# An attention and mixture-of-experts block on one core: weights laid out by chunk, rows through ScalarE's queue, outputs cleared in pieces, constant products in TensorE's waits

**Profile.** The page is one execution under the profiler, slowest core; times in us unless marked ns, Lnnn a source line. Parts: engine busy times, 40 slices in busy tenths (PEclk is TensorE's granted clock), DMA queues, the critical chain, the costliest instruction groups (busy, mean ns, idle before and its releaser), DMA issues. The chain is left out here.

```text
span 1031.8 us, 21946 instructions
## 1 busy us (share of the span) xinstructions
PE 820.5 (80%) x8135; PEld 656.7 (64%) x8135; DVE 756.3 (73%) x2031; ACT 575.4 (56%) x1777; POOL 419.1 (41%) x370
## 2 busy tenths in 40 slices
PE   3037999998999899988989998999899861078566
PEld 0036888786877778777768786877777740056354
DVE  3526777788889889889887888889788856056345
ACT  1215867775677567757765675687566720024422
POOL 1233332444734475266436544734374152015500
PEclk9569999999999999999999999999999985579889
DMA  9497000000100000000000000000000099965285
GB/s 301 137 371 241 1 13 1 23 12 7 49 21 12 7 27 2 12 5 25 12 1 6 22 12 3 4 21 2 3 24 2 2 203 234 212 168 143 68 326 219
DMA packets 69977, 76.16 MB, mean 74 GB/s; under 512 B 10771, under 2 KB 64299, under 8 KB 69872
## 3 DMA queue, kind: packets, MB, share of 16 engines
q1 hardware_dynamic: 58624, 65.43, 21.7%
q10 hardware_dynamic: 5440, 5.24, 1.5%
q0 software_dynamic: 5808, 4.09, 1.4%
HBM read 52.59 MB, written 34.66 MB: 85 GB/s over the span
## 5 line engine op out<-in xcount | busy, mean ns | idle before, releaser
L787 ACT ACTIVATE probs<-sc,neg_max 128x256 f32<-128x256 f32 x512 | 238.3, 500 | 32.6 <-DVE neg_max L907 32.6
L741 ACT ACTIVATE probs_t<-tb 128x512 f32<-128x512 f32 x256 | 140.0, 607 | 183.9 <-PE tb L1356 183.9
L650 POOL TENSOR_TENSOR rope_a<-rope_a,rope_b 128x512 f32<-128x512 f32 x80 | 103.6, 1295 | 290.0 <-DVE rope_b L895 289.2
L901 DVE TENSOR_REDUCE row_max<-sc 128x4 f32<-128x1024 f32 x128 | 155.3, 1213 | 32.1 <-PE sc L1344 31.8
L1356 PE MATMUL tb<-ident,probs 128*128 128x128 f32 x1024 | 137.6, 276 | 1.7 <-ACT probs_t L741 0.9
L1370 PE MATMUL tb<-probs_t,v 128*64 128x256 f32 x1024 | 128.0, 393 | 0.0
L1392 PE MATMUL op<-wo,heads_t 128*128 128x256 f32 x512 | 121.2, 380 | 0.8 <-DVE heads_t L930 0.8
L1356 PEld LDWEIGHTS tb<-ident,probs 128*128 128x128 f32 x1024 | 112.2, 141 | 12.5 <-issue 3.9
L787 ACT ACTIVATION_READ_ACCUMULATOR probs<-sc,neg_max 128x1 f32 x512 | 119.3, 233 | 0.0
L1344 PE MATMUL sc<-k_t,q_t 32*128 32x256 f32 x3072 | 110.7, 289 | 0.0
L1344 PEld LDWEIGHTS sc<-k_t,q_t 32*128 32x128 f32 x3072 | 97.7, 188 | 13.9 <-issue 13.9
(11 more groups left out here) (198 smaller groups left out, 1477.6 us busy)
## 6 DMA issues: line engine op xcount, KB each, us to landing
expert_rows_out<-zero SPq DMA_DIRECT2D x1, 12288.0 KB, 50.1
gathered<-expert_rows_out SPq DMA_DIRECT2D x8, 1536.0 KB, 9.2
w_gate_up<-in_w_gate SPq DMA_DIRECT2D x16, 384.0 KB, 7.1
w_gate_up<-in_w_up SPq DMA_DIRECT2D x16, 384.0 KB, 10.9
w_down<-in_w_down SPq DMA_DIRECT2D x16, 384.0 KB, 10.9
expert_rows_in<-zero SPq DMA_DIRECT2D x1, 3264.0 KB, 17.4
w_raw<-in_wqkv ACTq DMA_DIRECT2D x12, 256.0 KB, 11.7
mod_b<-modulation SPq DMA_DIRECT2D x8, 384.0 KB, 3.7
```

Source lines behind the costliest of these rows:

```text
L650: nc.gpsimd.tensor_tensor(rope_a[:, job.par], rope_a[:, job.par], rope_b[:, job.par], ALU.add).then_inc(roped, 1)
L741: nc.scalar.activation(dst, tb[bank][:, :], ACT.Copy).then_inc(drained[bank], 1)
L787: nc.scalar.activation(probs[:, par, i, h], sc[:, h, i], ACT.Exp, bias=neg_max[:, par, h, i:i + 1], accum_out=row_sum[:, par, h, i:i + 1]) ...
L901: nc.vector.tensor_reduce(row_max[:, par, heads], sc[:, heads], AX.X, ALU.max).then_inc(row_max_done, 1)
```

**Starting point.**

| what | value |
|---|---|
| time, median of 3 runs (lowest to highest) | 1029.32 us (1026.76 to 1029.41) |
| profiled execution: its own time, its span | 1033.57 us, 1031.8 us |
| busy share: PE, DVE, ACT, POOL | 80%, 73%, 56%, 41% |
| 100 to 800 us (attention): PE busy, granted clock, DMA share | 653.81 of 700 us, 0.99, 0.04 |
| 850 to 880 us (last batch's routing): granted clock | 0.50 |
| 880 to 900 us: busy time of every engine, DMA share, rate | 0.00, 1.03, 227 GB/s |
| 980 to 1000 us (gathers, then sums): DMA share, rate | 0.82, 323 GB/s |
| gate/up group of a chunk (L1645, 16 matmuls), at 938 us | 1.30 us on the chain |
| TensorE's waits in the last routing: for h, for the chosen experts | 7.7 us, 7.2 us |
| loads of w_gate, w_up and w_down, 16 each: size, us to landing | 384 KB each; 7.1, 10.9, 10.9 |

**Task.**

```python
# x: (8 batches, 256 tokens, 256); all f32
mod = (silu(c) @ wmod).reshape(8, 6, 1, 256)          # sa, ca, ga, sb, cb, gb; |ga|, |gb| >= 0.25
h = layernorm(x) * (1 + ca) + sa
x = x + ga * attention(h)       # 32 heads of 64, 8 KV heads, rope, window 128, a sink logit per head
h = layernorm(x) * (1 + cb) + sb
# 64 experts in 8 groups: sigmoid scores, 4 best groups, 6 best experts of a token
topk_w, topk_ids = grouped_topk(h @ gate_w, bias)
# each expert takes its first CAP = 48 tokens of all 2048; 256 -> 96 -> 256
buf = rows of h by expert and slot                     # (64, 48, 256)
out = (silu(buf @ w_gate) * (buf @ w_up)) @ w_down     # per expert
y = sum over the token's experts of topk_w * out
shared = (silu(h @ ws_gate) * (h @ ws_up)) @ ws_down
x = x + gb * (y + shared)
```

**Patch.** The weights come from the host as one array per chunk, partition by partition, so a chunk takes two DMAs in place of three and each partition's part is one run. The clearing of `expert_rows_out` leaves `setup` and becomes eight DMAs in the steps of batches 0 to 3. The modulation for the FFN is loaded by ScalarE's queue, and SyncE no longer waits for the shared expert of batch 6 before it loads weights. The first rows and the metadata are loaded by ScalarE's queue. In the last batch VectorE, not GpSimd, does the shared expert's activation, and TensorE multiplies the identity by itself 100 times in `end`, into a bank that nobody reads.

```diff
 def setup(...):  # SyncE
             sp.dma_start(xbuf.rearrange("(p n) m -> p n m", p=P), ...zero...).then_inc(late["zero_out"], 16)
-            sp.dma_start(ybuf.rearrange("(p n) m -> p n m", p=P),
-                         k["zero"][:, 0:M].unsqueeze(1).to_broadcast((P, B * S * K // P, M))).then_inc(late["zero_out"], 16)
 def attention(...):  # SyncE
+            def clear_outputs(piece):
+                sp.dma_start(ybuf.rearrange("(q p n) m -> q p n m", q=PIECES, p=P)[piece],
+                             k["zero"][:, 0:M].unsqueeze(1).to_broadcast((P, B * S * K // P // PIECES, M))).then_inc(late["zero_out"], 16)
             def step(n, b, l):
+                if 0 <= b < PIECES // 2 and l in (2, 6):
+                    sp.wait_ge(scores_done, n + 1)
+                    clear_outputs(2 * b + l // 4)
...
-                    if b > 1:
-                        await_read(sp, ffn_unit(b - 2, "SD"))
-                    if b > 0:
-                        load_b(b - 1)
             def end():
-                await_read(sp, ffn_unit(B - 2, "SD"))
-                load_b(B - 1)
                 sp.wait_ge(proj_done, units[NG_ALL - 3, "first"].pj + 1)
                 for a in range(w["first"]):
-                    load_gate_up(sp, t, w, a)
-                    load_down(sp, t, w, a)
+                    load_weights(sp, t, w, a)
                 sp.wait_ge(op_done, NG_ALL)
                 for a in range(w["first"], w["held"]):
-                    load_gate_up(sp, t, w, a)
-                    load_down(sp, t, w, a)
-                sp.wait_ge(meta_cleared, 1)
-                sp.wait_ge(rows_written, 1)
-                for a in range(ROWS):
-                    load_rows(sp, early, xbuf, a)
-                for q in range(2): ...  # metadata, two DMAs
+                    load_weights(sp, t, w, a)
 # GpSimd, end()
-                shared_act(B - 1)
                 fb = B - 1
                 scatter(fb, [(i, 0) for i in range(NT)])
...
+                pool.wait_ge(late["zero_out"], 16 * (1 + PIECES))
                 pool.wait_ge(scattered, 16 * (NT * K * fb + counts[0] + counts[1]))
                 pool.sem_inc(rows_written, 1)
 # ScalarE
             def step(n, b, l):
+                if b >= 0 and l == 6:
+                    if b > 0:
+                        await_read(act, ffn_unit(b - 1, "SD"))
+                    load_b(b)
             def end():
...
+                act.wait_ge(meta_cleared, 1)
+                act.wait_ge(rows_written, 1)
+                for a in range(ROWS):
+                    load_rows(act, early, xbuf, a)
+                for q in range(2): ...  # metadata, two DMAs
 # VectorE, end()
                 count_scatters()
                 sigmoid_gate(fb)
+                shared_act(dve, fb)
 # TensorE
+            def idle_products(count):
+                for i in range(count):
+                    nc.tensor.matmul(sc[:, i % R, 0, 0:P], ident[:], ident[:], start=True, stop=True, skip_group_check=True)
             def end():
+                idle_products(30)
                 turn_norm2(B - 1)
                 router(B - 1)
+                idle_products(30)
                 positions("end", B - 1)
+                idle_products(10)
                 ...  # the count of scatters
+                idle_products(10)
                 turn_shared(B - 1)
                 shared_down(B - 1)
+                idle_products(20)
 # weights
-def load_gate_up(sp, t, w, a): ...  # two DMAs, w_gate and w_up, runs of one expert each
-def load_down(sp, t, w, a): ...
+def load_weights(sp, t, w, a):
     r = a % w["held"]
+    sp.dma_start(w["gate_up"][r][:], t["w_gate_up"][a]).then_inc(w["weights_in"][r], 16)
+    sp.dma_start(w["down"][r][:], t["w_down"][a]).then_inc(w["weights_in"][r], 16)
```

More of the change, by code:

```diff
@@ L77 @@
 AHEAD = 2
+PIECES = 8
 TURN_BANKS = 2
@@ L192, in build @@
             k["zero"] = sa("zero", [P, ROW])
-            setup(nc, t, k, late, xbuf, ybuf, mod_dram)
-            attention(nc, t, k, w, early, late, xbuf, mod_dram)
+            setup(nc, t, k, late, xbuf, mod_dram)
+            attention(nc, t, k, w, early, late, xbuf, ybuf, mod_dram)
         experts(nc, t, w, early, x, ident, slot_weight, xbuf, ybuf, mod_dram)
@@ L208, in wait_alone, with setup @@
     eng.wait_ge(semaphore, value)
-def setup(nc, t, k, late, xbuf, ybuf, mod_dram):
+def setup(nc, t, k, late, xbuf, mod_dram):
     with ExitStack() as c:
@@ L386, in _, with attention @@
             last.then_inc(mod_done, 1)
-def attention(nc, t, k, w, early, late, xbuf, mod_dram):
+def attention(nc, t, k, w, early, late, xbuf, ybuf, mod_dram):
     x, ident = k["x"], k["ident"]
@@ L575, in residual, with shared_act @@
             eng.tensor_tensor(xb, xb, attn[:], ALU.add).then_inc(x1_done, 1)
+        def shared_act(eng, b):
+            eng.wait_ge(sg_step, 3 * b + 3)
+            await_read(eng, ffn_unit(b, "RS"))
+            eng.tensor_tensor(hs[:], sg[:, :, E:], rs[:, :, E:E + F], ALU.mult).then_inc(hs_step, 1)
+            eng.wait_ge(hs_step, 2 * b + 1)
+            eng.tensor_tensor(hs[:], hs[:], rs[:, :, E + F:], ALU.mult).then_inc(hs_step, 1)
         def add_shared(eng, b):
@@ L589, in load_gate @@
                 sp.dma_start(gate_a[:], mod_dram[bass.ds(b, 1), 2:3].to_broadcast((P, 1, M))).then_inc(gate_a_in, 16)
-            def load_b(b):
-                sp.dma_start(mod_b[:], mod_dram[bass.ds(b, 1), 3:6].to_broadcast((P, 3, M))).then_inc(mod_b_in, 16)
+            def clear_outputs(piece):
+                sp.dma_start(ybuf.rearrange("(q p n) m -> q p n m", q=PIECES, p=P)[piece],
+                             k["zero"][:, 0:M].unsqueeze(1).to_broadcast((P, B * S * K // P // PIECES, M))).then_inc(late["zero_out"], 16)
             def step(n, b, l):
+                if 0 <= b < PIECES // 2 and l in (2, 6):
+                    sp.wait_ge(scores_done, n + 1)
+                    clear_outputs(2 * b + l // 4)
                 if b >= 0 and l == 0:
@@ L601, in step @@
                     load_gate(b)
-                    if b > 1:
-                        await_read(sp, ffn_unit(b - 2, "SD"))
-                    if b > 0:
-                        load_b(b - 1)
             def end():
-                await_read(sp, ffn_unit(B - 2, "SD"))
-                load_b(B - 1)
                 sp.wait_ge(proj_done, units[NG_ALL - 3, "first"].pj + 1)
                 for a in range(w["first"]):
-                    load_gate_up(sp, t, w, a)
-                    load_down(sp, t, w, a)
+                    load_weights(sp, t, w, a)
                 sp.wait_ge(op_done, NG_ALL)
                 for a in range(w["first"], w["held"]):
-                    load_gate_up(sp, t, w, a)
-                    load_down(sp, t, w, a)
-                sp.wait_ge(meta_cleared, 1)
-                sp.wait_ge(rows_written, 1)
-                for a in range(ROWS):
-                    load_rows(sp, early, xbuf, a)
-                for q in range(2):
-                    sp.dma_start(early["meta"][q * PAIR_ROWS:q * PAIR_ROWS + CAP],
-                                 xbuf.rearrange("(e two s) m -> two s e m", two=2, s=CAP)[q, :, :, M:]).then_inc(early["meta_in"], 16)
+                    load_weights(sp, t, w, a)
             rounds(step, lambda: None, end)
@@ L654, in rope_lo @@
                 split(nc.gpsimd, turned_unit(job, par, 0), turned_unit(job, par, 1), rope_a[:, job.par]).then_inc(lo_done, 1)
[L656 to L662, removed]
             def scatter_rows(b, i, j):
@@ L672, in scatter @@
                 if b == 0:
-                    pool.wait_ge(late["zero_out"], 32)
+                    pool.wait_ge(late["zero_out"], 16)
                 for i, j in pairs:
@@ L692, in step @@
                 if ffn and l == 4:
-                    shared_act(b - 1)
+                    shared_act(pool, b - 1)
                 if b >= 0 and l == 2:
@@ L811, in turned_probs, with load_b @@
                 copy_out(n + 1, f"P{h}", probs_t[:, h].rearrange("p i s -> p (i s)"))
+            def load_b(b):
+                act.dma_start(mod_b[:], mod_dram[b:b + 1, 3:6].to_broadcast((P, 3, M))).then_inc(mod_b_in, 16)
             def step(n, b, l):
@@ L867, in end @@
                 unit_out(units["end", "HST"], hs_t[:], S, F)
+                act.wait_ge(meta_cleared, 1)
+                act.wait_ge(rows_written, 1)
+                for a in range(ROWS):
+                    load_rows(act, early, xbuf, a)
+                for q in range(2):
+                    act.dma_start(early["meta"][q * PAIR_ROWS:q * PAIR_ROWS + CAP],
+                                  xbuf.rearrange("(e two s) m -> two s e m", two=2, s=CAP)[q, :, :, M:]).then_inc(early["meta_in"], 16)
             rounds(step, start, end)
@@ L1509, in expert_weights @@
 def expert_weights(nc, ctx, base, end):
-    w = dict(gate_up=[], down=[], first=0, held=0, at=base, gate_up_in=[], down_in=[])
+    w = dict(gate_up=[], down=[], first=0, held=0, at=base, weights_in=[])
```

(17 more changed lines are left out.)

**After the run.** Change in run time: -3.1%.

The changed kernel took 996.99 us (median of 4, 995.89 to 999.47) where the kernel before took 1029.37 us on the same chip (1026.76 to 1032.51): a ratio of 0.9688, 95% interval 0.9655 to 0.972, or 32.4 us less. The profiled execution took 995.89 us.

A forecast was written before the change was run, and what follows sets the result against it. The prediction held that two stretches matter, neither bound by an engine's work: the start and the last routing. Savings of 10.5 + 24 + 4 + 4 = 42.5 us gave 987 us, with a range of 975 to 1000.

The forecast's parts named there:

- the two right stretches: The start, where every engine waits for SyncE's 10.57 us issue, and TensorE's 34.48 us wait after the last batch's routing.
- I count 10.5 us, carried whole to the end: Start: without SyncE's clearing issue the barrier opens at about 46.5 us, not 57; 10.5 us saved, attention being one chain.
- With its own queue the row load starts when the scatters have landed: Last routing: row loads, issued at 891.39 us behind thirteen weight chunks in SyncE's queue, would no longer stand behind them.
- 24 us saved: Last routing: scatters landed at 872 us, rows issued and read by 879, where TensorE had waited until 902.72.
- the longer runs would bring the weights at 320 GB/s or more: Last routing: one long run per partition and chunk loads weights at the gathers' 320 GB/s or more, in place of 227.
- with the router I count 4 us: First expert chunks: at full clock a gate/up group takes 1.30 us in place of 2.83; 4 us with the router.
- 6.5 were counted: Last routing: 30 idle products at about 0.22 us each take 6.5 us and fit in a wait of 7.7.
- shrink with the faster weights by perhaps 4 us together: Expert steps: two later waits for rows behind weights, 7.41 and 6.08 us, lose perhaps 4 us together.
- Scatters come about 4 us sooner, since GpSimd no longer does the shared activation first: Last routing: the last scatter, issued at 871.16 us before, comes about 4 us sooner with GpSimd freed of the activation.
- the 8 us counted for the clock and the later waits: Two terms: 4 us for the higher clock with the router, 4 us for the two later waits for rows.

**Why the prediction was right, and which terms were not.**

The forecast was 987 us with a range of 975 to 1000; the kernel took 996.99 us, 32.4 us less than before where 42.5 were forecast. It named the two right stretches and sized one of them right.

The main cause: both stretches were barriers between blocks (no engine goes on until all have arrived) held by SyncE, which was still issuing DMAs. In eight of the ten traces the next block began 0.4 us after the last DMA that SyncE or ScalarE issued (in the other two, 1.6 and 3.7 us after). At the start, taking the clearing of 12 MB out of the setup let attention begin at 46.20 us in place of 56.95, and with that DMA alone put back the kernel's ratio to the one before rose from 0.9688 to 0.9787, by 10.2 us (known to about 5). In the last routing, TensorE's first transpose of expert rows came 45.45 us after VectorE's multiply by the last attention gate ("after the gate" below) in place of 64.53, 19.1 us sooner. Of these, 14.6 us came from three parts together: the earlier start of the weights, their longer runs, and the rows' own queue. With all three undone the transpose stood at 60.05 us and the ratio at 0.9912. What brought the other 4.5 us is open: VectorE's doing the activation, the products and the moved modulation load remained in that run. Since the parts changed which engine issues last, their shares do not add up one by one.

Point by point:

- The start, "I count 10.5 us, carried whole to the end": right, and for the reason given; 10.75 us in the trace, 10.2 us timed.
- "With its own queue the row load starts when the scatters have landed": true, but not what it was taken for. With the old layout and the late start kept and only the rows on ScalarE's queue, the rows were issued 34.8 us after the gate, but SyncE still issued weights until 51.5 us and the barrier opened only then: 8.1 us of the 14.6. With everything changed except the queue, nothing was lost (ratio 0.9685, transpose at 45.56 us). The early start alone gave 8.35 us. Any two of the three that were tried together (early start with the layout, early start with the queue) gave all of it; the layout alone, and layout with queue, were not tried.
- "24 us saved" up to the experts' first transpose: this term was too large. It put that transpose at 879 us of the old time line, 40.8 us after the gate; 45.45 were measured. 2.8 us of the 4.6 us were lost before the rows could be issued (36.6 us after the gate in place of 33.8) and 1.8 us from there to the transpose. The step that failed is that the longer runs would bring the weights at 320 GB/s or more and so out of the way. They came at 249 to 290 GB/s in the stretches of the routing (about 230 before), and were still in flight when the scatters and rows were: with only two chunks of weights loaded there in place of nine, the transpose came at 36.9 us, 8.5 us sooner. The Trainium skill says of queues in "DMA: Bandwidth & Descriptors", section "Issuing engines are not separate DMA queues": DMAs of different issuing engines run on the same 16 engines and interleave, and a second issuing engine saves only the time of issuing. The trace agrees: on ScalarE's queue beside the weights a row load took 8.1 us to land, without them 3.5. The forecast also gave the metadata no time: their issue held ScalarE for 6.52 us, from 38.5 to 45.0 us after the gate, and the barrier opened 0.4 us later; with only two chunks loaded there it took 2.01 us.
- The higher clock, "with the router I count 4 us": not given by the products. The first 30 took 6.86 us where 6.5 were counted, and fitted into the wait. They brought the clock to 0.86 and then 1.00 in two stretches of 10 us, from 10.5 to 30.5 us after the gate, where without them it is 0.50 (1.2 GHz), and the scatter indices came 1.3 us sooner; but the wait ended with the scatters' landing and the metadata's issue, and without the products the kernel's ratio was 0.9666 and the transpose at 44.78 us, the same. TensorE then stands idle for 13.4 us before the first rows; the clock is at 0.50 in the last 6.9 us of it, and the first gate/up group again took 2.83 us. The second took 1.52 us in place of 2.83, but without the products it took 1.53, so that gain is not theirs.
- The two later waits for rows behind weights, which should "shrink with the faster weights by perhaps 4 us together": they did not; 5.89 and 7.70 us in place of 7.41 and 6.08. From the first transpose to the end the trace gives 2.2 us in all, which is not clear of chance: the changed kernel has 126.9 us there, with the rows on SyncE's queue it had 123.6, without the products 129.8.
- "Scatters come about 4 us sooner, since GpSimd no longer does the shared activation first": the last scatter was issued 6.34 us after the indices in place of 9.80, 3.5 us, as forecast; only the traces show it, no run undid it alone.

By the traces, 10.75 + 19.08 + 2.23 = 32.1 us, against the 32.4 timed. The forecast's range held because the start was right and the last routing short by 5 us; of the 8 us counted for the clock and the later waits, 2.2 showed behind the first transpose.

**What to carry to other kernels.**

Before a barrier between blocks, look for the engine that leaves last and count DMA issuing as its work: a DMA of many short pieces can hold its issuing engine for long (10.57 us for the 12 MB of clearing), and through the barrier holds all the others. When several remedies clear the same wait, undo them one at a time and all together: here undoing either the layout or the queue showed no loss, undoing both with the early start cost 23 us. Before keeping TensorE's clock up, see what ends the wait: here it was DMAs, and 100 products moved the time by nothing that could be measured.

**What the runs showed that was not expected.**

Attention's 64 steps are the same in all ten traces but for the pieces of clearing and the loads, and yet took between 775.30 us (the changed kernel) and 781.75 us (with six chunks held), with 781.24 us before; so much belongs to no part of the change. The same step took 10.27 us in the trace of before (from 544.28 us) and 8.88 us in that of after (from 531.79 us). The same start of that step in both, before and then after (busy times, granted clock, DMA share, GB/s):

```profile
544.30:547.70 3.40, 3.40 (x56) 3.19 (x56) 1.55 (x5) 0.05 (x1) 1.94 (x2) 0.67 0.06 14
```

```profile
531.80:535.00 3.20, 3.20 (x65) 3.07 (x58) 2.71 (x8) 1.22 (x3) 1.95 (x2) 1.00 0.06 14
```

TensorE was granted 0.67 of its clock in the one (0.50, its 1.2 GHz level, from 544.60 to 546.00 us) and 1.00 in the other, busy throughout in both. Shortly before, in both, it had stood idle for the same wait for VectorE, 1.86 us in the one and 1.85 us in the other; so that wait alone does not tell the two apart, and why the clock fell in one only is not shown. The score matmuls of that step took 394 and 286 ns in the mean. A single profile of this kernel can so be off by some 6 us, and the difference of two profiled spans (38.0 us here) by more than the difference of the timed medians shows (32.4).

Metadata in 64-byte pieces hold their issuer too, and in the changed kernel, through it, the barrier: two DMAs of 96 KB took 6.52 us to issue on ScalarE beside nine chunks of weights, and 2.01 us beside two.
